# Attention scores made twice: by queries for the maximum, by keys for the exponential

### What is the reference?

```python
def _L0_gnn_ref(node_state, adjacency, Wq, Wk, Wv, Wo, bo):     # HEADS = 8, HEAD_DIM = 16
    q = split_heads(node_state @ Wq.T)
    k = split_heads(node_state @ Wk.T)
    v = split_heads(node_state @ Wv.T)
    scores = jnp.einsum('bhqd,bhkd->bhqk', q, k) / math.sqrt(HEAD_DIM)
    log_adj = jnp.log(adjacency + 1e-06)
    scores = scores + log_adj[:, None, :, :]
    attn = jax.nn.softmax(scores, axis=-1)
    out = jnp.einsum('bhqk,bhkd->bhqd', attn, v)
    ...
    return out @ Wo.T + bo
...
x = x + _L0_gnn_ref(_layernorm(x, axis=-1), adj, ...)
x = x + _L0_ffn_ref(_layernorm(x, axis=-1), ...)      # gate, top 2 of 8, experts 128 -> 512 -> 128
```

### Which lines change?

The scores are made twice. The first matmul, queries on the partitions, serves the maximum alone, and runs 15 steps ahead of the product (`LEAD = 14`); a step is now one head with all 256 queries. The maxima of a batch are collected in `nmax`, split into two bf16 parts (`npart`), transposed by a matmul, and written by DMA as two more rows of `qp`, against rows of ones in `kp`. The second matmul (`shifted`), keys on the partitions and a contraction of 98, gives the scores less the maximum, already transposed; ScalarE takes the exponential in place in PSUM, and VectorE multiplies by adjacency plus epsilon in one operation. The adjacency and the small weights are laid out transposed on the host. The projections run four batches ahead, the loop has four batches in its body where it had two, and the experts' weights are loaded in the last batches. `POOL_HEADS` is empty, so that all products are VectorE's. The expert stage is the same.

```diff
+MAX_PARTS = 2
+LEAD = 14
+POOL_HEADS = ()
...
-            pipeline(eng, body, -4, 4, (NB - 8) // 2, 2, NB + 3, chains)
+            pipeline(eng, body, -5, 4, (NB - 12) // 4, 4, NB + 3, chains)
...
+                    for k in range(MR):
+                        sp.dma_start(qp[KS + k:KS + k + 1, q], nT[k * HEADS:(k + 1) * HEADS, :]).then_inc(s_nm[q], DMA)
...
-            loads = (-1, 0, 1, 2, 3, NB - 4, NB - 3, NB - 2)
+            loads = tuple(range(NB - 7, NB + 1))
...
             def exps(b, m, G):
 
-                act.wait_ge(s_max, G + 1)
-                ge(act, s_t, G - 1)
-                for j in range(2):
-                    ins = s.activation(ex[:, m % 2, j * N:(j + 1) * N], psS[:, m % 2, j * N:(j + 1) * N],
-                                       ACT.Exp, bias=nmax[:, m % 4, j:j + 1])
+                act.wait_ge(s_st, G + 1)
...
+                    ins = s.activation(psT[:, m % 2, :], psT[:, m % 2, :], ACT.Exp)
                 ins.then_inc(s_exp, 1)
...
+                    off, head = (m + LEAD) // GR, (m + LEAD) % GR
+                    if has(b, off, NB):
+
+                        _, q = use(i, par, off)
+                        dve.wait_ge(s_s, G + LEAD + 1)
+                        v.tensor_reduce(nmax[:, q, :, head], psS[:, m % 2, :].rearrange("p (c k) -> p c k", c=NC),
                                         AX.X, ALU.max, negate=True).then_inc(s_max, 1)
...
-                    if m == 6 and tail:
+                    if m == 7 and tail:
                         ge_apart(dve, s_res, b)
...
+                        ge(dve, s_av, 2 * b - 2 + m // HG + 1)
+                        dve.wait_ge(s_exp, G + 1)
+                        v.scalar_tensor_tensor(out=pT[:, m, :], in0=adj_in[:, q, :], scalar=ADJ_EPS,
+                                               in1=psT[:, m % 2, :], op0=ALU.add, op1=ALU.mult).then_inc(s_mul, 1)
...
                     if m == 3 and last:
                         dve.wait_ge(s_gate, b - 1)
...
-                    if m == 2 and tail:
+                    if m == 3 and tail:
                         dve.wait_ge(s_otp, b)
...
-                    if m == 6 and last:
+                    if m == 7 and last:
                         dve.wait_ge(s_rank, b - 1)
...
-            def transposes(b, m):
-                G = b * GR + m
-                pe.wait_ge(s_exp, G + 1)
-                ge(pe, s_mul, G - 1)
-                for k in range(4):
-                    ins = t_.transpose(psT[:, m % 2, k * P:(k + 1) * P], ex[:, m % 2, k * P:(k + 1) * P], ident[:, :])
-                ins.then_inc(s_t, 1)
...
+            def shifted(b, i, par, off, m, G):
+
+                n, q = use4(i, par, off)
+                if m == 0:
+                    pe.wait_ge(s_nm[q], DMA * MR * (n + 1))
+                m2 = (m - 2) % GR
+                if m2 in POOL_HEADS:
+                    ge(pe, s_exp, G - 1)
+                else:
+                    ge(pe, s_mul, (b + off - (m < 2)) * ND + on_vector(m2))
+                for c in range(NC):
+                    ins = t_.matmul(psT[:, m % 2, c * N:(c + 1) * N], kp[:, q, m, c * P:(c + 1) * P],
+                                    qp[:, q, m, :], start=True, stop=True)
+                ins.then_inc(s_st, 1)
...
+                    off, head = (m + LEAD + 1) // GR, (m + LEAD + 1) % GR
+                    if has(b, off, NB):
+                        scores(b, i, par, off, head, b * GR + (m + LEAD + 1))
+                    off, head = (m + 2) // GR, (m + 2) % GR
+                    if has(b, off, NB):
+                        shifted(b, i, par, off, head, b * GR + (m + 2))
+                    if m == 1 and has(b, -1, NB):
+                        values(b - 1, use(i, par, -1)[1], 1)
+                    if m == 5 and has(b, 0, NB):
+                        values(b, use(i, par, 0)[1], 0)
```

More of the change, by code:

```diff
@@ L123, in adj_moe_kernel @@
     VW = P // HG
-    GR = NC * HEADS // 2
+    GR = HEADS
+    ND = GR - len(POOL_HEADS)
+    MR = MAX_PARTS
     KS = sum(PRODUCTS) * HD
@@ L266, in adj_moe_kernel @@
         s_store = [sem(f"s_store{p}") for p in range(2)]
-        s_pack = [sem(f"s_pack{p}") for p in range(2)]
+        s_pack = [sem(f"s_pack{p}") for p in range(4)]
+        s_nm = [sem(f"s_nm{p}") for p in range(4)]
+        s_np = sem("s_np")
+        s_ntp = sem("s_ntp")
+        s_nt = sem("s_nt")
+        s_ones = sem("s_ones")
         s_ln = sem("s_ln")
@@ L332, in ge_apart, with upto, on_vector, on_pool @@
             wait_apart(eng, s_waited, s, v)
-        def group_of(m):
-            return m // (GR // NC), 2 * (m % (GR // NC))
+        def upto(v, most):
+            return min(v, most) if isinstance(v, int) else v
+        def on_vector(m):
+            return sum(h not in POOL_HEADS for h in range(m + 1))
+        def on_pool(m):
+            return sum(h in POOL_HEADS for h in range(m + 1))
+        def products_done(eng, b, m):
+            ge(eng, s_mul, upto(b, NB) * ND + on_vector(m) if m >= 0 else upto(b, NB) * ND)
+            if POOL_HEADS:
+                ge(eng, s_mulp, b * len(POOL_HEADS) + (on_pool(m) if m >= 0 else 0))
         def has(v, off, count):
@@ L372, in use, with use4 @@
         def use(i, par, off):
-            return i + (par + off) // 2, (par + off) % 2
+            return 2 * i + (par + off) // 2, (par + off) % 2
+        def use4(i, par, off):
+            return i + (par + off) // 4, (par + off) % 4
         def batch_of(view, b):
@@ L521, in later_constants, with product, normaliser, scatters @@
                                padrow[:, :, 0:D]).then_inc(s_sur, DMA)
-            def body(b, i, par):
+            def product(b, i, par, m):
+                _, q = use(i, par, 0)
+                k = POOL_HEADS.index(m)
+                ge_apart(pool, s_exp, b * GR + m + 1)
+                ge_apart(pool, s_av, 2 * b - 2 + m // HG + 1)
+                g.scalar_tensor_tensor(out=pT[:, m, :], in0=adj_in[:, q, :], scalar=ADJ_EPS, in1=exs[:, k, :],
+                                       op0=ALU.add, op1=ALU.mult).then_inc(s_mulp, 1)
+            def normaliser(rstd, shift, mv, signal):
+                link(g.tensor_scalar(rstd, mv[:, :, 1], LN_EPS, None, ALU.add))
+                link(g.tensor_tensor(rstd, rstd, neg_half[:, :], ALU.pow))
+                link(g.tensor_tensor(shift, mv[:, :, 0], rstd, ALU.mult))
+                g.tensor_tensor(shift, shift, minus1[:, :], ALU.mult).then_inc(signal, 1)
+            def scatters(q, c):
+                for s in range(SLOTS):
+                    k = c * SLOTS + s
+                    g.indirect_dma_start(xs, bass.IndirectOffsetOnAxis(ap=posi[:, q, k:k + 1], axis=0),
+                                         rows[:, q, c, s, :], None).then_inc(s_sc[q], DMA)
+            def body(b, i, par):
+                if has(b, 3, NB):
+                    h, q = use(i, par, 3)
+                    pool.wait_ge(s_qk, b + 4)
+                    link.count(g.tensor_tensor(halves(rest), halves(qk), part_of(q, 0), ALU.subtract))
+                    link(g.tensor_tensor(part_of(q, 1), halves(qk), part_of(q, 0), ALU.subtract))
+                    g.tensor_tensor(part_of(q, 2), halves(rest), part_of(q, 1),
+                                    ALU.subtract).then_inc(s_parts, 1)
                 if has(b, -3, NB):
@@ L530, in body @@
                     ge_apart(pool, s_pos, b - 2)
[L531 to L545, removed]
+                    scatters(q, 0)
@@ L546, in body @@
+                if has(b, 4, NB):
+                    h, q = use(i, par, 4)
+                    ge_apart(pool, s_ln, b + 5)
+                    normaliser(rstd[:, q, :], shift[:, q, :], mv[:, q], s_rstd)
+                    if isinstance(b, int) and b == -4:
+                        pool.wait_ge(s_w, DMA * 4)
                     pool.wait_ge(s_xin[q], DMA * (h + 1))
-                    g.tensor_tensor(chunks(x1[:, tile_span((b + 3) * NC, NC)]), chunks(xin[:, q, :]),
+                    g.tensor_tensor(chunks(x1[:, tile_span((b + 4) * NC, NC)]), chunks(xin[:, q, :]),
@@ L548, in body @@
                                     bo_bc[:, :].unsqueeze(1).broadcast_to([P, NC, D]), ALU.add).then_inc(s_xb, 1)
-                if isinstance(b, int) and b == -1:
+                if isinstance(b, int) and b == -3:
                     later_constants()
[L551 to L558, removed]
+                for m in POOL_HEADS:
+                    if has(b, 0, NB):
+                        product(b, i, par, m)
+                    if m == POOL_HEADS[0] and has(b, -3, NB):
+                        scatters(use(i, par, -3)[1], 1)
@@ L559, in body @@
+                if not POOL_HEADS and has(b, -3, NB):
+                    scatters(use(i, par, -3)[1], 1)
                 if has(b, -1, NB):
@@ L562, in body @@
                     ge_apart(pool, s_x2, b - 1)
[L563 to L568, removed]
+                    normaliser(rstd2[:, :], shift2[:, :], mv2, s_rstd2)
```

(126 more changed lines are left out.)

283 lines of the change are left out of this document (119 added, 164 removed).

### What did one profiled run look like?

The page is one execution under the profiler, slowest core; times in us unless marked ns, Lnnn a source line. Parts: engine busy times, 40 slices in busy tenths (PEclk is TensorE's granted clock), DMA queues, the critical chain, the costliest instruction groups (busy, mean ns, idle before and its releaser), DMA issues.

```text
span 807.3 us, 29395 instructions
## 1 busy us (share of the span) xinstructions
PE 705.0 (87%) x7309; PEld 616.9 (76%) x7310; DVE 599.3 (74%) x1925; ACT 593.1 (73%) x1571; POOL 569.4 (71%) x704
## 2 busy tenths in 40 slices
PE   3599989989899898998989995299999999999994
PEld 1477777777777777777777774199999999999993
DVE  1478999989999899898998994565666565655552
ACT  3468888888888888888888883177777776777762
POOL 5635777777778777787777745267878778778685
PEclk9999999999999999999999996599999999999997
DMA  2956646455464554645546551245445445444452
GB/s 69 216 152 166 185 135 160 111 147 133 123 169 103 147 142 117 161 112 141 152 117 154 159 135 44 63 61 68 63 61 72 62 66 69 62 69 66 62 68 31
DMA packets 109764, 88.68 MB, mean 110 GB/s; under 512 B 12440, under 2 KB 99104, under 8 KB 109728
## 3 DMA queue, kind: packets, MB, share of 16 engines
q1 hardware_dynamic: 85056, 68.95, 33.1%
q0 software_dynamic: 24096, 19.03, 17.0%
q10 hardware_dynamic: 576, 0.27, 0.1%
HBM read 51.87 MB, written 36.32 MB: 109 GB/s over the span
## 4 chain that ended last, share of the span: by engine, by line
PE 58%; DVE 14%; issue 12%; DMA 5%; ACT 5%; POOL 3%; DVEq 1%; SPq 1%; POOLq 1%; ACTq 0%
PE psO L950 8%; PE psS L1078 7%; PE psT L1078 6%; PE psQ L1090 6%; PE psR L1090 6%; PE psT L935 5%; DVE pT L777 5%; PE psQ L981 4%; PE psS L926 4%; ACT ex L603 3%; DMA out<-yw,xr 3%; PE psR L988 2%; DVE onehot L812 2%; PE psR L1017 2%; PE psR L1008 2%
## 5 line engine op out<-in xcount | busy, mean ns | idle before, releaser
L583 POOL DMA_INDIRECT out<-yw,xr x136 | 211.6, 1556 | 78.9 <-DVE yw L900 37.6
L603 ACT ACTIVATE ex<-psS,nmax 128x256 f32<-128x256 f32 x512 | 215.0, 472 | 62.2 <-DVE nmax L742 53.5
L742 DVE TENSOR_REDUCE nmax<-psS 128x2 f32<-128x512 f32 x256 | 174.7, 683 | 52.7 <-PE psS L926 52.4
L534 POOL DMA_INDIRECT routed_rows<-rows,posi x128 | 127.3, 994 | 74.5 <-DVE posi L785 42.6
L777 DVE TENSOR_TENSOR pT<-psT,adjT 128x512 f32<-128x512 f32 x256 | 173.2, 676 | 0.3 <-PE psT L935 0.2
L935 PE MATMUL psT<-ident,ex 128*128 128x128 f32 x1024 | 154.7, 273 | 0.0
L888 DVE TENSOR_SCALAR hT<-psT,b1T 128x128 f32<-128x128 f32 x272 | 83.0, 346 | 94.5 <-PE psT L1078 78.0
L935 PEld LDWEIGHTS psT<-ident,ex 128*128 128x128 f32 x1024 | 120.7, 141 | 3.6
L926 PE MATMUL psS<-kp,qp 96*128 96x256 bf16 x512 | 99.1, 274 | 13.2 <-DMA kp<-qk_parts 11.8
L694 ACT ACTIVATE hT<-psS,b1T 128x128 f32<-128x128 f32 x272 | 84.0, 359 | 14.5 <-issue 11.9
L950 PE MATMUL psO<-pT,vaug 128*32 128x128 f32 x2048 | 82.9, 280 | 11.6 <-DVE pT L777 11.5
(11 more groups left out here) (136 smaller groups left out, 1211.7 us busy)
## 6 DMA issues: line engine op xcount, KB each, us to landing
qk_parts<-parts SPq DMA_DIRECT2D x32, 384.0 KB, 2.7
xr<-routed_rows SPq DMA_DIRECT2D x136, 65.0 KB, 1.9
adj_in<-in_adj SPq DMA_DIRECT2D x32, 256.0 KB, 3.3
qp<-qk_parts SPq DMA_DIRECT2D x32, 192.0 KB
kp<-qk_parts SPq DMA_DIRECT2D x32, 192.0 KB
xin<-in_x SPq DMA_DIRECT2D x32, 128.0 KB, 3.3
qp<-qk_parts SPq DMA_DIRECT2D x32, 128.0 KB
kp<-qk_parts SPq DMA_DIRECT2D x32, 128.0 KB
```

Source lines behind the costliest of these rows:

```text
L534: g.indirect_dma_start(xs, bass.IndirectOffsetOnAxis(ap=posi[:, q, k:k + 1], axis=0), rows[:, q, c, s, :], None).then_inc(s_sc[q], DMA)
L583: g.indirect_dma_start(out, bass.IndirectOffsetOnAxis(ap=xr[:, v, D:D + 1].bitcast(U32), axis=0), yw[:, v, :], None, compute_op=ALU.add).t ...
L603: ins = s.activation(ex[:, m % 2, j * N:(j + 1) * N], psS[:, m % 2, j * N:(j + 1) * N], ACT.Exp, bias=nmax[:, m % 4, j:j + 1])
L742: v.tensor_reduce(nmax[:, (m + 2) % 4, :], psS[:, m % 2, :].rearrange("p (j k) -> p j k", j=2), AX.X, ALU.max, negate=True).then_inc(s_max, 1)
```

### How long did it take before?

| | before |
|---|---|
| time, median of 3 runs | 809.78 us (809.49 to 810.67) |
| profiled execution: time | 808.98 us |
| profiled execution: span | 807.3 us |
| TensorE (PE) busy | 705.0 us, 87% |
| VectorE (DVE) busy | 599.3 us, 74% |
| ScalarE (ACT) busy | 593.1 us, 73% |
| GpSimd (POOL) busy | 569.4 us, 71% |
| PE busy, 240 to 320 us | 72.93 of 80 us |
| DVE busy, 240 to 320 us | 73.41 of 80 us |
| ACT busy, 240 to 320 us | 68.09 of 80 us |
| PE busy, 520 to 807 us | 270.99 of 287 us |
| DVE busy, 520 to 807 us | 163.87 of 287 us |

### What happened to the run time?

Change in run time: +28.9%.

The changed kernel takes 1045.16 us (median of 4 runs, 1037.37 to 1049.32) against 809.91 us. The ratio is 1.289, 95% interval 1.284 to 1.294: the change costs 235 us. The profiled execution of the changed kernel has a span of 1035.7 us, 228.4 us more than the 807.3 us before.

A forecast was written before the change was run, and what follows sets the result against it. VectorE was taken to bound the attention; 5.0 us of waits and added operations against 1.2 us made 3.8 us a batch, 122 us in 32, plus 5 us filling, less 9 us returned: 118 us more, 928 us (870 to 975 us).

The forecast's parts named there:

- What bounds the attention: Attention stage: VectorE sets the pace, busy 73.41 of 80 us; the largest gain open is most of its idle time.
- The three waits: VectorE's idle time in steps 3 (gate, 1.5 us) and 7 (ranking, 2.1 us; residual, about 0.7 us): 4.3 us together.
- 0.4 us of other waits: Attention, each batch: VectorE's waits beyond those of steps 3 and 7, put at 0.4 us within 5.0 us.
- The filling: Filling, counted apart from the 32 batches' 122 us: costs about 5 us more.
- Added operations of VectorE: Attention, each batch: two small operations added to VectorE's eight maxima and eight products, 0.3 us.
- The ends of the stage: Last two batches of attention: their maxima are made earlier, which returns about 9 us.
- The expert stage: Expert stage: unchanged.
- The way to a faster kernel: Attention: TensorE still stays ahead, about 0.8 us of idle a batch goes, 784 us; chance of faster 0.09.

### Why was the prediction right in direction and wrong in size?

The main cause of the measured 235 us is the order of TensorE's program. The new matmuls of the shifted scores must wait until VectorE has read the same PSUM half (product m, the multiplication by the adjacency in step m), and they were put ahead of the other work of step m (one head of a batch); so the transposes, projections, gate and ranking of that step, which VectorE reads right after product m, can't start before it ends. Moving only those matmuls to the end of each step took the kernel from 1045.2 to 918.6 us, with the same instructions. The second cause is TensorE's clock, which fell to 0.76 of full speed on average. To bring it up, the matmuls of the first scores (those for the maxima) were run five times over in some steps, in time that TensorE else spent waiting: in four steps of a batch in the old order, which gave a granted clock of 0.97, and in three with the shifted scores last, which gave 0.99. At these clocks the order still made 120 us (987.3 against 866.9 us).

- **What bounds the attention: right for the kernel before, half right for the one after.** The prediction said that VectorE sets the pace, and that what the change takes from TensorE and ScalarE buys little. It bought nothing, and VectorE's eight maxima and eight products a batch last as long as before (675 and 676 ns). But in the changed kernel VectorE was busy 65% and TensorE 70%: the pace is that of the two waiting for each other in turn.
- **The three waits: right, with sizes near.** Predicted were 2.1 us a batch before the ranking read, 1.5 us before the gate read and 0.7 us before the second layer norm, 4.3 us together; measured were 1.9, 1.8 and 1.1 us, together 4.7 us. They were priced at full clock; with the clock brought to 0.97 in the old order they were 1.9, 1.4 and 0.8 us, so the nearness does not hang on the slow clock.
- **"0.4 us of other waits": the term that failed.** The maxima's wait for their scores and the product's for its exponential came to 2.9 us a batch. In steps 5 and 6 the values (the matmuls of the exponentials with v) and the output projection stand behind the late shifted scores too, and TensorE falls behind with the next scores. With the clock brought to 0.97 in the old order, the maxima still waited 1.3 us a batch; with the shifted scores at the end of every step and the clock at 0.99 they waited 0.05 us.
- **The clock: left out of the sum.** Every matmul was priced from rows at a granted clock of 1.00. In the changed kernel TensorE waited for VectorE's product in 111 of 178 steps, 1.3 us on average, and was busy 70%; the granted clock was 0.76 on average, a mix of full speed (2.4 GHz) and half (1.2 GHz). The 16 value matmuls that took 1.07 us at full clock took 1.94 us at half. The repeated scores, which hold the clock up, made the kernel 58 us faster in the old order (1045.2 to 987.3 us), and 51.7 us faster with the shifted scores last (918.6 to 866.9 us). The clock alone does not account for the miss: the 987.3 us lie above the 975 us at which the predicted range ended, though the repeated matmuls may cost some time of their own.
- **The filling: too small.** 5 us were predicted; the first product came 21.5 us later (52.0 instead of 30.5 us). What makes it later was not tested.
- **Added operations of VectorE: too small.** 0.3 us a batch were predicted, 0.8 us measured (14.0 against 13.2 us busy). The two new operations, which split the maxima into parts, take 0.46 us (296 and 161 ns). Three older small operations became longer, by 0.85 us together, and a fourth shorter by 0.50 us.
- **The ends of the stage: one right, one left out.** The last batches were predicted to return 9 us. At the steady excess, 7.1 us a batch, the 31.9 batches between the first product and the last would lose 226 us; 204 us were measured, so 22 us returned. By the starts of the products, about 9 us of them returned in the last six batches. The other 13 us returned in the first five, for which the forecast had nothing: they took 94.7 us where five steady ones take 108 us (before the change 72.6 us, as long as steady ones).
- **The expert stage: as predicted.** From its first expert matmul to the end it took 286.6 us, before 285.5 us.

The sum thus runs: 7.1 us a batch instead of 3.8 us, 16 us more of filling and 3 us more behind the last product, against 13 us more returned. That is 228 us in the profile where 118 us had been forecast.

The way to a faster kernel that the prediction weighed, 784 us if TensorE stays ahead of VectorE, was not reached by any run. The nearest, with the shifted scores last and the clock at 0.99, took 866.9 us: VectorE idled 2.0 us a batch (1.3 us before the change) and was busy 13.9 us (13.2 us).

The Trainium skill, page "TensorE: Matmul & The Clock Gate", section "A second HAM failure mode: psum-queue depth-cycling", tells of a kernel whose TensorE pauses briefly between groups of matmuls, often enough that its clock swings between half and full. The trace here is of this kind, though its pauses are waits for VectorE's product: a mean granted clock of 0.76 with waits of at most 2.1 us before the shifted scores, and matmuls of one line at 0.39 and 0.61 us in neighbouring steps.

What remains open: 57 us between 866.9 and 809.9 us. The profile puts 23 us of it in the later first product and most of the rest in the ranking read and VectorE's longer busy time, but neither was taken away by itself.

### What carries over to other kernels?

When an engine's program gets a wait for another engine's read of a buffer, everything behind that wait in the program inherits it. List what the other engine will need from there next, and put that ahead of the wait. When work is taken from an engine that was kept busy, price the rest at the lower clock as well: here the waits that appeared in it came with a granted clock of 0.76, and the maxima's wait behind it was 2.5 us a batch where it was 1.3 us at a clock of 0.97. A stall of this kind is found by comparing, for one step of both traces, which of the two engines starts first: before the change the ranking products started 0.15 us ahead of VectorE's product, after it 2.4 us behind.

### What did the runs show of the hardware?

A kernel can be faster with more for TensorE to do: 1,024 more matmuls, repeats of the first scores run while TensorE else waited, took 58 us off the changed kernel's time, with the granted clock at 0.97 instead of 0.76. The low clock came though no single wait of TensorE before the shifted scores was longer than 2.1 us.

Some small VectorE operations take four times as long when they meet GpSimd's subtractions (those that split queries and keys into parts). Timeline of the changed kernel:

```profile
301.37 1.15 POOL L588 TENSOR_TENSOR rest<-qk,parts 128x512 f32<-128x512 f32 x1 [1.45 <-ACT parts L674]
301.81 0.76 DVE L837 TENSOR_TENSOR possel<-onehot,posn 128x32 f32<-128x32 bf16 x1
...
303.71 1.16 POOL L590 TENSOR_TENSOR parts<-rest,parts 128x512 bf16<-128x512 f32 x1
304.17 0.72 DVE L844 CAST posi<-posf 128x4 uint32<-128x4 f32 x1
...
324.23 0.18 DVE L837 TENSOR_TENSOR possel<-onehot,posn 128x32 f32<-128x32 bf16 x1
```

Both VectorE operations start after GpSimd's and end within 0.05 us of GpSimd's (302.57 and 302.52, 304.89 and 304.87); the one at 324.23, ahead of GpSimd's, took 0.18 us. The product, with one input in PSUM, kept its 676 ns throughout. The cast took 628 ns on average here and at most 171 ns before, when the operation that met the subtraction was the one-hot comparison (681 ns on average then, 184 ns now). The Trainium skill, page "SBUF — State Buffer", section "Who interferes with whom", says that a VectorE operation with two inputs in SBUF contends with GpSimd's reads for a shared port, that one in a two-port mode, which a cast can enter, contends too, and that whichever issues first keeps the ports for its whole instruction. These rows agree; which mode the cast ran in, no row shows. No run took GpSimd's subtractions away, so the share of VectorE's 0.8 us that is due to it is not measured.
